# Fused attention and feed-forward layer: the last batch's gated products and down projection move to the final head-group steps

## The diff under test

For the last batch the gated product with its rounding no longer runs in the first half. It runs as `product(3, k)` in the second half: k = 0 and 1 in step 13 (after units 0 and 3), k = 2 in step 14 and k = 3 in step 15 (each after unit 0). Gate, up, the rounded activations and the scratch of that batch have buffers of their own; memory of weights no longer needed is used again. The last batch's 32 down matmuls stand directly before the last output projection and add into the same PSUM pair, so that the four separate additions to `res` fall away. The three rotary multiplications become one over 1024 elements against a table (cos, sin, -sin in pairs), and GpSimd's one addition becomes two of 256 elements with a stride. The order of the units within a step is changed, so that tiles 3 and 2 alternate, and with it the places of the products with v and of the maskings. The buffer declarations are left out of the diff below.

```diff
--- before.py
+++ after.py
@@ -55,16 +55,18 @@
 ROWS = 3 * HD
 MROWS = ROWS + 2
 
-PAIRS = [(3, 0, 1), (3, 1, 1), (2, 0, 1), (2, 1, 1), (1, 0, 2), (0, 0, 2)]
+PAIRS = [(2, 0, 1), (3, 0, 1), (2, 1, 1), (3, 1, 1), (1, 0, 2), (0, 0, 2)]
 NP = len(PAIRS)
 NX = 2 * NP
 STEPS = B * G
-TILE_EXPS = ((3, 4), (2, 8), (1, 10), (0, 12))
+TILE_EXPS = ((2, 6), (3, 8), (1, 10), (0, 12))
+MASKED = {tile: at + 1 for at, (tile, _) in enumerate(TILE_EXPS)}
 EARLY = 2 * (TT - 1)
 LAST_UNITS = ((1,), (2,), (3,), (4, 5))
 SQ = 32
 BLOCKS = T // SQ
 PARTS = ((0, 0), (0, 1), (1, 0))
+END_PRODUCTS = {(STEPS - 3, 0): 0, (STEPS - 3, 3): 1, (STEPS - 2, 0): 2, (STEPS - 1, 0): 3}
 
 
 def width(tile):
...
@@ -409,7 +418,10 @@
             def add_qk(j, k):
                 pool.wait_ge(s_rot, TT * j + k + 1)
                 pool.wait_ge(s_qkt, TT * j + k + 1)
-                pool.tensor_tensor(qk[k % 2][:], rot1[k % 2][:], rot2[k % 2][:], ALU.add).then_inc(s_qk, 1)
+                by_cos, by_sin, turned = [t.rearrange("p (e o) -> p e o", o=2) for t in
+                                          (rot[k % 2][:, 0], rot[k % 2][:, 1], qk[k % 2][:])]
+                pool.tensor_tensor(turned[:, :, 0], by_cos[:, :, 0], by_sin[:, :, 1], ALU.add)
+                pool.tensor_tensor(turned[:, :, 1], by_cos[:, :, 1], by_sin[:, :, 0], ALU.add).then_inc(s_qk, 1)
 
             def body(i, last=False):
                 for k in range(TT):
...
@@ -523,10 +535,14 @@
 
             def gelu(j, k):
                 act.wait_ge(s_ga, TT * j + k + 1)
-                act.wait_ge(s_prod, TT * j + k + 1)
-                act.activation(gate[k % 2][:], pair_g[:], ACT.Gelu_apprx_tanh).then_inc(s_gel, 1)
+                if j < B - 1:
+                    act.wait_ge(s_prod, TT * j + k + 1)
+                elif k >= 2:
+                    act.wait_ge(s_prod, TT * j + k - 1)
+                gate_k, up_k = gated(j, k)
+                act.activation(gate_k[:], pair_g[:], ACT.Gelu_apprx_tanh).then_inc(s_gel, 1)
                 act.wait_ge(s_up, TT * j + k + 1)
-                act.copy(up[k % 2][:], pair_u[:]).then_inc(s_upc, 1)
+                act.copy(up_k[:], pair_u[:]).then_inc(s_upc, 1)
 
             act.wait_ge(s_relu, 1)
             act.activation(warm[:], shift[:], ACT.Relu)
...
@@ -685,26 +701,19 @@
                 dve.wait_ge(s_wsum, n + 1)
                 dve.tensor_tensor(w8_chunk(n), w_chunk(n), w_big[:, n % 2, :], ALU.subtract).then_inc(s_w8[n], 1)
 
-            def rope_part(k, lo, n):
-
-                return rope_sb[:, k, lo:lo + n].unsqueeze(1).broadcast_to([P, 2 * H, n])
-
             def rotary(j, k):
                 dve.wait_ge(s_qkv, TT * j + k + 1)
                 dve.wait_ge(s_qk, TT * j + k + 1)
-                src = bank[0].rearrange("p (h d) -> p h d", h=2 * H)
-                pairs = bank[0].rearrange("p (h e o) -> p h e o", h=2 * H, o=2)
-                r2 = rot2[k % 2][:].rearrange("p (h e o) -> p h e o", h=2 * H, o=2)
-                dve.tensor_tensor(rot1[k % 2][:].rearrange("p (h d) -> p h d", h=2 * H), src,
-                                  rope_part(k, 0, HD), ALU.mult)
-                dve.tensor_tensor(r2[:, :, :, 0], pairs[:, :, :, 1], rope_part(k, 16, 8), ALU.mult)
-                dve.tensor_tensor(r2[:, :, :, 1], pairs[:, :, :, 0], rope_part(k, 24, 8),
+                shape = [P, 2, 2 * H, HD]
+                src = bank[0].rearrange("p (h d) -> p h d", h=2 * H).unsqueeze(1).broadcast_to(shape)
+                table = rope_sb[:, k, :].rearrange("p (a d) -> p a d", a=2).unsqueeze(2).broadcast_to(shape)
+                dve.tensor_tensor(rot[k % 2][:].rearrange("p a (h d) -> p a h d", h=2 * H), src, table,
                                   ALU.mult).then_inc(s_rot, 1)
 
-            def add_down(i, k, banks=DOWN_BANK):
+            def add_down(i, k):
                 dve.wait_ge(s_down, TT * i + k + 5)
                 t = bass.ds(TT * i + k, 1)
-                dve.tensor_tensor(res[:, t, :], bank[banks[k]][:, 0:D].unsqueeze(1), res[:, t, :],
+                dve.tensor_tensor(res[:, t, :], bank[DOWN_BANK[k]][:, 0:D].unsqueeze(1), res[:, t, :],
                                   ALU.add).then_inc(s_res, 1)
 
             def early_max(e):
...
@@ -738,35 +747,42 @@
                 dve.tensor_tensor(parts[:, 1], m_neg[n % 2][:], parts[:, 0].bitcast(F32),
                                   ALU.subtract).then_inc(s_m, 1)
 
-            def product(j, k, second=lambda: None, fourth=lambda: None, fifth=lambda: None):
-
-                o, step = k % 2, 3 * (TT * j + k)
+            def product(j, k, second=lambda: None, fourth=lambda: None):
+
+                o, step, end = k % 2, 3 * (TT * j + k), j == B - 1
+                gate_k, up_k = gated(j, k)
+                prod_k, big_k = (prod_end, big_end[o]) if end else (prod, big[o])
+                summed_k = summed_end if end else summed[o]
                 dve.wait_ge(s_upc, TT * j + k + 1)
                 dve.wait_ge(s_gel, TT * j + k + 1)
                 dve.wait_ge(s_pst, step + 1)
-                dve.tensor_tensor(prod[:], up[o][:], gate[o][:], ALU.mult).then_inc(s_prod, 1)
+                dve.tensor_tensor(prod_k[:], up_k[:], gate_k[:], ALU.mult).then_inc(s_prod, 1)
                 second()
                 dve.wait_ge(s_prod, TT * j + k + 3)
                 if k != 1:
                     dve.wait_ge(s_a8, 3 * j + max(1, k))
                 else:
                     dve.wait_ge(s_a8v, j + 1)
-                dve.tensor_scalar(big[o][:].bitcast(U16), prod[:].bitcast(U16), 0x7F80, None,
+                dve.tensor_scalar(big_k[:].bitcast(U16), prod_k[:].bitcast(U16), 0x7F80, None,
                                   ALU.bitwise_and).then_inc(s_pst, 1)
                 dve.wait_ge(s_pst, step + 2)
-                dve.tensor_scalar(big[o][:], big[o][:], TINY, ROUND_B, ALU.max, ALU.mult).then_inc(s_pst, 1)
+                dve.tensor_scalar(big_k[:], big_k[:], TINY, ROUND_B, ALU.max, ALU.mult).then_inc(s_pst, 1)
                 fourth()
                 dve.wait_ge(s_pst, step + 3)
-                dve.tensor_tensor(summed[o][:], prod[:], big[o][:], ALU.add).then_inc(s_pst, 1)
-                if k:
+                if end and k:
+                    dve.wait_ge(s_a8, 3 * j + k + 1)
+                dve.tensor_tensor(summed_k[:], prod_k[:], big_k[:], ALU.add).then_inc(s_pst, 1)
+                if k or end:
                     rounded(j, k)
-                fifth()
 
             def rounded(j, k):
 
+                end = j == B - 1
                 dve.wait_ge(s_pst, 3 * (TT * j + k) + 4)
                 dve.wait_ge(s_down, TT * j + TT)
-                dve.tensor_tensor(act8[:, 2 * k:2 * k + 2, :], summed[k % 2][:], big[k % 2][:],
+                dve.tensor_tensor((act8_end if end else act8)[:, 2 * k:2 * k + 2, :],
+                                  (summed_end if end else summed[k % 2])[:],
+                                  (big_end if end else big)[k % 2][:],
                                   ALU.subtract).then_inc(s_a8 if k + 1 < TT else s_a8v, 1)
 
             def lo(i, k):
...
@@ -780,9 +796,11 @@
                 rotary(i + 1, 0)
                 for k in range(3):
                     add_down(i, k)
-                product(i + 1, 0)
+                if i + 1 < B - 1:
+                    product(i + 1, 0)
                 add_down(i, 3)
-                rounded(i + 1, 0)
+                if i + 1 < B - 1:
+                    rounded(i + 1, 0)
 
             def prologue():
 
...
@@ -838,29 +856,24 @@
                         rotary(i, k + 1)
                         if last:
                             early_max(2 * k)
-                    if k == 0:
-                        if not last:
-                            layer_stats(i + 1)
+                    if last:
+                        lo(i, k)
+                    elif k == 0:
+                        layer_stats(i + 1)
                         lo(i, 0)
                     elif k == 1:
                         product(i, k, second=lambda: lo(i, 1))
                     elif k == 2:
-                        product(i, k, second=lambda: lo(i, 2),
-                                fourth=(lambda: None) if last else (lambda: turned_xn(i + 1)))
-                    elif last:
-                        lo(i, k)
-                        product(i, k, second=lambda: reduce_max(0, 3), fourth=lambda: reduce_max(0, 4),
-                                fifth=lambda: reduce_max(0, 5))
+                        product(i, k, second=lambda: lo(i, 2), fourth=lambda: turned_xn(i + 1))
                     else:
                         product(i, k)
                         lo(i, k)
                 if last:
+                    for u in range(EARLY // 2, NP):
+                        reduce_max(0, u)
                     split_max(0)
-                    reduce_max(1, 0)
-                    for k in range(TT):
-                        add_down(i, k, LAST_DOWN_BANK)
```

(60 more changed lines are left out.)

## The program it belongs to

```python
xn = layernorm(x)                                    # over the 256 features
q, k, v = heads(xn @ Wq.T), heads(xn @ Wk.T), heads(xn @ Wv.T)
q = q * cos + rotate_half(q) * sin                   # pairs (a, b) -> (-b, a)
k = k * cos + rotate_half(k) * sin
att = softmax(causal(q @ k.T / sqrt(16)))
attention = merge(att @ v) @ Wo.T
gate, up = qdot(xn, w_gating[0]), qdot(xn, w_gating[1])   # e4m3 operands, bf16 result
ffn = qdot(gelu(gate) * up, w_linear)                # the product is rounded to e4m3 too
out = x + attention + ffn
```

## Baseline

| | before |
|---|---|
| median of 3 runs (lowest to highest) | 300.44 us (299.91 to 302.08) |
| profiled execution: its time, its span | 301.28 us, 299.4 us |
| mean granted TensorE clock | 0.937 |
| TensorE busy | 254.3 us (85%) |
| VectorE busy | 244.4 us (82%) |
| ScalarE busy | 178.9 us (60%) |
| GpSimd busy | 106.1 us (35%) |
| VectorE busy, 120 to 130 us / 170 to 190 us / 270 to 290 us | 8.10 of 10 / 18.39 of 20 / 7.67 of 20 |
| TensorE busy in the same stretches | 10.00 / 19.60 / 18.54 |
| rotary operations of VectorE, mean of one: 512 elements, 256, 256 | 686, 416, 414 ns |
| row maxima of VectorE over 1024 PSUM elements, mean of one | 1192 to 1216 ns |
| rotary addition on GpSimd, 512 elements, mean of one | 1481 ns |

### Its profile

How to read it: one execution, slowest core, us unless ns; L and a number is a source line. 1 busy time by engine, 2 the same in 40 slices (tenths; PEclk the granted TensorE clock), 3 DMA queues, 4 the chain that set the end, 5 groups by cost and what they waited for, 6 DMA issues and landing times.

```text
span 299.4 us, 5659 instructions
## 1 busy us (share of the span) xinstructions
PE 254.3 (85%) x2080; PEld 152.9 (51%) x2080; DVE 244.4 (82%) x384; ACT 178.9 (60%) x333; POOL 106.1 (35%) x180
## 2 busy tenths in 40 slices
PE   0678848699779979985869999999999999999993
PEld 0656523476557657653546444444554454544462
DVE  3889999759988998799986689888888988895335
ACT  2694778426953873443047577777567767678641
POOL 6222240015312421121004255646454463556440
PEclk9999975699999979998795899999999999999999
DMA  6941000045599543530002466665544544520022
GB/s 229 392 161 67 0 1 2 7 148 207 152 184 184 202 190 94 196 134 0 3 2 65 89 205 206 201 203 109 105 104 119 117 93 78 111 74 4 1 72 71
DMA packets 21395, 34.30 MB, mean 115 GB/s; under 512 B 1772, under 2 KB 8556, under 8 KB 21368
## 3 DMA queue, kind: packets, MB, share of 16 engines
q1 hardware_dynamic: 21368, 33.94, 40.3%
HBM read 18.94 MB, written 14.68 MB: 112 GB/s over the span
## 4 chain that ended last, share of the span: by engine, by line
PE 57%; DVE 27%; issue 9%; ACT 4%; DMA 2%; SPq 0%; DVEq 0%; ACTq 0%
PE pair_u L1204 13%; PE pair_g L1173 10%; PE pair_x L977 6%; DVE m_neg L727 5%; PE pair_u L1173 4%; PE pair_x L978 3%; DVE prod L747 3%; PE pair_y L1010 2%; PE pair_x L1212 2%; DVE big L754 2%; PE pair_x L1010 2%; DVE summed L760 2%; DVE hl L774 2%; PE pair_x L1058 2%; DMA w_raw<-L_attn_Wq 2%
## 5 line engine op out<-in xcount | busy, mean ns | idle before, releaser
L626 ACT ACTIVATE probs<-pair_g 128x512 f32<-128x512 f32 (+2 forms) x128 | 63.0, 529 | 20.8 <-PE pair_g L1173 18.7
L436 POOL TENSOR_SCALAR_AFFINE_SELECT probs<-probs 128x512 f32<-128x512 f32 x64 | 40.8, 638 | 70.2 <-ACT probs L626 69.8
L727 DVE TENSOR_REDUCE m_neg<-pair_x 128x2 f32<-128x768 f32 (+3 forms) x47 | 51.1, 1086 | 8.1 <-PE pair_x L997 7.0
L1173 PE MATMUL pair_g<-q_st,k_st 50*128 50x128 f32 (+3 forms) x170 | 52.5, 381 | 4.9 <-ACT probs L626 2.3
L412 POOL TENSOR_TENSOR qk<-rot 128x512 f32<-128x512 f32 x16 | 23.7, 1481 | 87.7 <-DVE rot L701 81.1
L727 DVE TENSOR_REDUCE m_neg<-pair_y 128x2 f32<-128x1024 f32 (+3 forms) x46 | 45.2, 982 | 8.3 <-PE pair_y L997 7.2
L1204 PE MATMUL pair_u<-probs,v_st 128*32 128x128 f32 (+3 forms) x512 | 48.0, 451 | 0.0
L1173 PEld LDWEIGHTS pair_g<-q_st,k_st 50*128 50x128 f32 x170 | 27.7, 194 | 25.8 <-issue 10.0
L626 ACT ACTIVATE probs<-pair_u 128x512 f32<-128x512 f32 (+1 forms) x64 | 33.8, 528 | 9.9 <-PE pair_u L1173 9.3
L1010 PE MATMUL pair_y<-k_st,q_st 48*128 48x128 f32 (+3 forms) x124 | 34.5, 381 | 3.1 <-DVE hl L774 2.1
L1010 PE MATMUL pair_x<-k_st,q_st 48*128 48x256 f32 (+3 forms) x126 | 35.9, 392 | 0.7 <-DVE m_neg L727 0.7
(11 more groups left out here) (136 smaller groups left out, 573.2 us busy)
## 6 DMA issues: line engine op xcount, KB each, us to landing
q_scr<-hl SPq DMA_DIRECT2D x24, 256.0 KB
k_scr<-hl SPq DMA_DIRECT2D x24, 256.0 KB
q_st<-q_scr SPq DMA_DIRECT2D x32, 192.0 KB, 4.4
k_st<-k_scr SPq DMA_DIRECT2D x32, 192.0 KB, 4.8
res<-L_attn_x SPq DMA_DIRECT2D x4, 512.0 KB, 3.5
out<-res SPq DMA_DIRECT2D x3, 512.0 KB, 3.0
w_raw_gu<-L_ffn_w_gating SPq DMA_DIRECT2D x2, 512.0 KB, 5.4
w_raw_gu<-L_ffn_w_gating SPq DMA_DIRECT2D x1, 1024.0 KB, 8.5
```

The lines of the kernel that those rows point to most:

```text
L436: pool.affine_select(diag, diag, [[0, HG], [1, P]], ALU.is_ge, 0.0, base=0, channel_multiplier=-1).then_inc(s_sel, 1)
L626: act.activation(probs[(n + 1) % 2][tile][:, 2 * o + p:2 * o + p + nh, :], small_bank(n + 1, u, o)[:, 0:nh * w].rearrange("p (h q) -> p h ...
L727: dve.tensor_reduce(heads, scores, AX.X, ALU.max, negate=True).then_inc(s_free[b], 1)
L1173: done = pe.matmul(small_bank(n, u, o)[:, hh * w:(hh + 1) * w], k_st[g][part, p + hh, j * P:(j + 1) * P], q_st[g][part, p + hh, j * P:T], ...
```

## Forecast, written ahead of the run

VectorE was taken to set the pace before the second half's loop, TensorE and VectorE both over 90% busy within it. From 300.4 us, minus 7 for the earlier loop start, plus 2.8 at the end: 296.2 us, range 292.5 to 299.3.

## On the chip

The kernel now needs 1.1% less time.

| | before | after |
|---|---|---|
| median of 20 runs each (lowest to highest) | 301.71 us (299.91 to 304.95) | 299.07 us (295.79 to 309.94) |
| ratio to before, 95% interval | | 0.9891 (0.9865 to 0.9918) |
| span of the profiled execution | 299.4 us | 297.1 us |
| TensorE / VectorE busy | 254.3 / 244.4 us | 251.4 / 241.9 us |
| mean granted TensorE clock | 0.937 | 0.913 |

The change makes the kernel 1.1% faster. The ratios leave out executions more than 1.5% above the fastest of their kernel (seven of 20 after the change, one of 20 before), so that 0.9891 is not 299.07 over 301.71, and as the profile of the order alone is of such an execution (309.40 us), no stage is timed from it.

A forecast was written before the change was run, and what follows sets the result against it.

The forecast's parts named there:

- the move of the last batch's products and down projection: Second half: its loop starts about 7 us sooner, the end loses about 2.8 us.
- VectorE sets the pace between 130 and 150 us: Before the second half's loop: VectorE busy 19.2 of 20 us, TensorE 14.5; taking work away starts the loop 7 us sooner.
- the products, put at 5.7: Ahead of the second half's loop: first product saves nothing, second about 1.2 us, third and fourth 4.5 us together.
- the four additions, put at 1.5: Ahead of the second half's loop: dropping four additions to `res` of 0.42 us each gives 1.5 us more.
- The fourth product ahead of the final transpose: At the end: VectorE needs 2.9 us for it after 289.39, so the final transpose starts at 292.3, not 291.02.
- The down matmuls behind it: After the fourth product: 32 matmuls take 3.5 us; the projection's second half starts at 297.2, not 294.37.
- Three fit: Second half, VectorE busy 7.67 of 20 us: three of four moved products, about 2.9 us each, fit where it has room.
- the prediction's strongest way to no gain: Second half's loop: longer low TensorE clock, plus rotary chains 0.3 us longer in batches 0 to 2; together 5 us, ending at 301.
- The unit order: Second half's loop, both engines over 90% busy: shifts waits of tenths of a us; counted as nothing, 1 us either way.
- The rotary operation: Rotary chain: one operation about 1.2 us where three took 1.27; GpSimd's two strided additions may cost as much again.

## Afterwards

### Why the prediction was right, and what it left out

The prediction was 296.2 us, 4.2 below the 300.4 it started from; measured were 299.07 against 301.71, or 3.3 us by the ratio of 0.9891 (301.71 times 0.0109). The number came near, in part by luck: two errors cancelled. The prediction put the move of the last batch's products and down projection at 4.2 us net, and the new unit order and rotary operation at nothing. By the stages of the profiled execution it is the other way round. The move starts the loop of the second half 6.0 us sooner and gives 6.0 us back in the last three steps and the tail; what is left is 1.9 us, which the order and the rotary operation give. A second execution of the same kernel gave back 3.7 and lost 1.3 us to a wait for a transfer, so that the move kept 1.2. And the kernel with the new order and rotary operation but without the move measured a ratio of 0.9892, the same as the whole. So most of the measured gain, in these traces, is from the parts that were counted as nothing, and the main cause of its smallness is that the end took back the greater part or all of what the start won.

- The claim that VectorE sets the pace between 130 and 150 us and that its work taken away starts the loop about 7 us sooner: right, with the products and the down projection's additions worth 6.0 of it. From the last batch's first rotary multiplication to step 0's transpose the time fell from 58.55 to 51.47 us, by 7.1. With the products moved alone it was 52.67 us. The order and the rotary operation alone gave 57.50, so that 6.0 us belong to the products and the additions, and about 1 to the other parts (2 against a second trace of before, 59.49), mostly the rotary operation, which alone gave 57.98. How the 6.0 are shared between the products, put at 5.7, and the four additions, put at 1.5, no run took apart.

- The fourth product ahead of the final transpose, put at 1.3 us: right at full clock. From step 14's transpose to step 15's it took 5.18 us where the kernel with everything but the moved products took 3.93, 1.25 us more.

- The down matmuls behind it, put at 1.5 us of net loss: close. From the final transpose to the first addition of the projection the changed kernel took 6.08 us, against 4.37 before and 4.37 again when the end work was left out: 1.7 us.

- "Three fit", the first three products in VectorE's free time of steps 13 and 14: this step failed. One product was counted at 2.9 us, and the two of step 13 took 9.0 together (263.91 to 272.88 us), as VectorE's operations were stretched next to GpSimd's: 1.38 us for one that takes 0.43, 1.11 for one of 0.68. With GpSimd's maskings of these steps cut to 4 of their 128 columns the second product's first three operations fell back to 0.68, 0.43 and 0.43 us, the first's did not, and step 13's transpose came 1.2 us sooner. At full clock the late transpose makes TensorE wait 0.63 us in step 14, and steps 12 to 15 take 21.61 us, against 19.66 with the new order and no moved products: 2.0 us, of which the fourth product is 1.25. The Trainium skill, "SBUF — State Buffer", section "SBUF: two separate sides", says that a GpSimd operation and a VectorE operation in a two-port mode, or one with two SBUF inputs where GpSimd's reads SBUF, hold one shared port pair in turn, each for a whole instruction; by that rule all five operations of a product can wait, and the trace agrees: the four maskings beside the products took 3.93 us where undisturbed ones took 0.64 each.

- TensorE's clock at the loop's start, the prediction's strongest way to no gain: the low clock did come for longer, 0.50 and 0.51 from 140 to 160 us where it was 0.67 and 0.85 before, and the loop still started about 7 us sooner. Together with longer rotary chains it was put at 5 us, and such a loss is not seen.

- TensorE's clock at the end: this was missed. In the profiled execution of the changed kernel the granted clock fell to 0.50, the 1.2 GHz level, from 270 to 272 us and again from 280 to 282, after stretches in which TensorE had short waits for ScalarE (busy 1.48 of 2 us). A projection of 12 matmuls then took 2.5 us and not 1.7. Steps 12 to 15 were 23.94 us with the fall and 21.61 in a second execution of the same kernel without it, a difference of 2.3 us. TensorE's instructions and waits in step 13 ahead of the fall were the same as in a kernel without the moved products, which kept the clock, and as in the second execution; so they do not explain the fall by themselves. Whether the moved products have a part in it stays open: three of four traces with them show a fall in these steps and one of seven without them, that of the order alone in an execution of 309.40 us, and with the products moved under the old order the 0.50 stood right behind a wait of TensorE for VectorE of 1.37 us. The Trainium skill, "TensorE: Matmul & The Clock Gate", section "What's actually happening", says that the clock has only the two rates; the trace agrees, with 0.50 and 1.00 in the windows on either side of the fall (0.77 in the one that it lies in) and the 0.42 and 0.28 us of the same matmul.

- The unit order, counted as nothing with 1 us either way: a little too low. The order alone measured a ratio of 0.9949, 1.5 us, of which the stages show 0.9 net, with two effects inside. Over the steps with row maxima it saves 2.3 us (100.6 to 98.3), probably because long and short maxima alternate there, which no run took apart; in the last three steps, which have no maxima, it loses 1.4 (18.25 to 19.66), in part because TensorE waits 0.35, 0.35 and 0.52 us for ScalarE in one step where it waited 0.45 and 0.28.

- The rotary operation, counted as no gain and possibly a loss of 0.3 us for each block: it is a gain. Alone it measured 0.9924 (0.9889 to 0.9958), of which its stages show 0.6 us (1.6 against the second trace of before). GpSimd's additions did get longer, 2.18 us for a block in the mean and not 1.48, and no loss from that is seen.

The stages add up for the two executions of the changed kernel, against the kernel with the order and the rotary operation only: 6.0 and 6.2 us won at the start; 4.3 and 2.0 lost in steps 12 to 15; 1.7 lost in the tail; and in the second 1.3 lost to a wait for a transfer. Net, the move of the products gave 0.0 and 1.2 us in these traces, and the order and rotary operation 1.9 against the first trace of before (2.9 against the second). What stays open is how much of the 1.1% each part holds in the mean. The products alone measured 0.9921, order and rotary together 0.9892, and the whole 0.9891 in 20 runs and 0.9825 in another comparison; the intervals are as wide as the differences, the gains of the parts timed alone add up to about twice the whole's 1.1%, and the first 110 us, in which mainly the rotary operation changes anything, vary by up to 2.5 us between executions. A kernel before compared with itself gave 1.002 (0.9991 to 1.005), so an uneven comparison doesn't explain the parts' gains.

### What to carry to other kernels

Work moved from a full stage to a later one with room has two prices there, and the room must be counted with both: the operation's length beside what other engines do at that place (here two products took 9.0 us beside GpSimd, where one by itself takes 3.0), and what the last piece and everything behind it add to the tail, which nothing can hide (here 3.0 us of the 6.0 won). When parts of a change are timed alone and differ by half a per cent, compare stages between events that all the kernels have, and take more than one trace of each: most stages here repeated within 0.1 us (18.25 and 18.25, 98.30 and 98.37) where whole times scatter by 2 us and more, and where one did not (58.55 and 59.49, 23.94 and 21.61) a single trace would have misled. And time the parts that were counted as nothing: here they held most of the gain.

### What the runs showed of the hardware that was not expected

- The same TensorE stream, with the same waits, kept the full clock in steps 13 and 14 in one execution and fell to 0.50 in another of the same kernel; these steps took 21.61 and 23.94 us.
- An operation of VectorE with one SBUF input (0.43 us) took 1.38 us beside GpSimd's 512-column subtraction, which itself took 1.71 us where it takes 1.28 undisturbed.
- One multiplication of 1024 float32 elements from PSUM, the input read twice through a repeated dimension, took 1.22 us; two strided GpSimd additions of 256 elements took 0.85 us each, where a dense one of 512 took 1.28.
